# A graph layer on one core: index tables at the start, sort counting and the late repair moved between engines

### Which function is being tuned?

```python
h = jnp.maximum(_layernorm(x, axis=-1), 0.0)
# edge messages: source row of h beside the edge's attributes
m_in = jnp.concatenate([h[src], edge_attr], axis=1)
z = jax.nn.relu(m_in @ msg_w1 + msg_b1)
messages = z @ msg_w2 + msg_b2
aggregated = jax.ops.segment_sum(messages, dst, num_segments=100000)
# node update
u_in = jnp.concatenate([h, aggregated], axis=1)
u = jax.nn.relu(u_in @ upd_w1 + upd_b1)
out = x + u @ upd_w2 + upd_b2
```

### What does the change do?

The indices of the first two groups come in a load of their own (8 rows of sources, 8 of destinations), are transposed by one TensorE operation, and GpSimd starts 16 gathers from them before the order of the keys is known; if the keys prove unsorted they are gathered again. Node tile 0 is loaded from ScalarE's queue ahead of the weights. The counting of the sort, in its branch, is done by GpSimd and no longer by VectorE, which has no branch left. The casts and copies of `in_idx` go to ScalarE. The work for the scatter tables goes into group 0 (`end_rows`) and group 1 (`scatter_tables`) on VectorE, and its transposes into group 1 on TensorE. The split of the bias into three bf16 parts uses rows 0, 32 and 64. Layer norm of the first group takes the source tiles with the dense ones. The flag of the late repair is read in group 1, and its branch stands ahead of the last scatter.

```diff
+        raw = run[0][0:FIRST, 0:P].bitcast(i32)
+        rawf = run[0][0:FIRST, P:2 * P]
...
+            for n, d in enumerate((src, dst)):
+                sp.dma_start(raw[n * AHEAD * C:(n + 1) * AHEAD * C, :],
+                             d[0:AHEAD * GE].rearrange("(m p) -> m p", p=P)).then_inc(s_raw, 16)
...
-            load_x(0, 0)
...
+            sp.sem_inc(s_gathered, 1)
...
+            load_attr(0, 0)
+            load_x(GN, 1)
+            load_attr(GE, 1)
+            load_x(2 * GN, 2)
+            sp.wait_ge(s_mrow, 1)
+            sp.dma_start(mask_dram, mrow[:, :]).then_inc(s_mstore, 16)
+            sp.wait_ge(s_mstore, 16)
+            load_mask(0, 0)
+            load_mask(1, 1)
...
+            def first_gather(n, t, g, landed_sem):
+                for c in range(C):
+                    pool.indirect_dma_start(t[:, c, :], None, x,
+                                            bass.IndirectOffsetOnAxis(first_idx[:, n, g, c:c + 1], 0)).then_inc(landed_sem, 16)
+            pool.wait_ge(s_first, 1)
+            first_gather(0, xs[0], 0, s_xs0)
+            first_gather(1, xd[0], 0, s_src[0])
+            first_gather(0, xs[1], 1, s_src[1])
+            first_gather(1, xd[1], 1, s_src[1])
             pool.wait_ge(s_flag, 1)
             unsorted = pool.value_load(flags[0:1, 0:1])
             with pool.If(unsorted != 0):
...
+                    with pool.Fori(0, GE) as c:
+                        n = c * STEPS + 1
+                        pool.wait_ge(r_step[b], n)
+                        pool.tensor_tensor(out=cmp_a, in0=dst_f, in1=every(dkey[:, bass.ds(c, 1)]), op=ALU.subtract).then_inc(r_step[b], 1)
...
+                for g in range(AHEAD):
+                    pool.wait_ge(s_src[g], landed(g))
+                    for n, t in enumerate((xs[g], xd[g])):
+                        for c in range(C):
+                            pool.indirect_dma_start(t[:, c, :], None, x,
+                                                    bass.IndirectOffsetOnAxis(in_idx[:, g, n, c:c + 1], 0)).then_inc(s_again, 16)
...
-            pool.wait_ge(s_idx, 2)
-            for g in range(AHEAD):
-                gather(0, xs[g % R], g)
-                gather(1, xd[g % R], g)
-            pool.wait_ge(s_idx, 5)
+            pool.wait_ge(s_in_idx, 2)
...
+                if g == 1:
+                    pool.wait_ge(s_idx, 2)
+                    pool.wait_ge(s_late_flag, 1)
+                    late = pool.value_load(flags[0:1, 1:2])
                 if g > 0:
                     pool.wait_ge(v_oute, g)
                     pool.wait_ge(s_store[(g - 1) % R], 16 * ((g - 1) // R + 1))
                     scatter(g - 1, row_idx)
...
-            pool.wait_ge(v_oute, G)
-            pool.wait_ge(s_store[LAST % R], 16 * (LAST // R + Q))
             for k in range(R):
                 pool.wait_ge(s_scat[k], 16 * C * (LAST // R))
-            scatter(LAST, out_idx)
-            for k in range(R):
-                pool.wait_ge(s_scat[k], 16 * C * (LAST // R + (k == 0)))
-            pool.wait_ge(s_flag, 2)
-            late = pool.value_load(flags[0:1, 1:2])
             with pool.If(late != 0):
+                pool.wait_ge(s_store[LAST % R], 16 * (LAST // R + Q))
                 for k in range(R):
                     pool.wait_ge(s_keep[k], 16 * (LAST // R))
...
+            pool.wait_ge(v_oute, G)
+            pool.wait_ge(s_store[LAST % R], 16 * (LAST // R + Q))
+            scatter(LAST, out_idx)
+            pool.wait_ge(s_scat[LAST % R], 16 * C * (LAST // R + 1))
...
+            act.dma_start(xin[0][:, :, :], node_rows(x, 0)).then_inc(s_x[0], 16)
...
+            act.wait_ge(s_sorted_keys, 1)
+            nc.scalar.activation(sf, srow[:, :], ACT.Copy).then_inc(s_ends, 1)
+            nc.scalar.activation(df, d_cur, ACT.Copy).then_inc(s_ends, 1)
+            for n in range(2):
+                act.wait_ge(s_ends_ps, n + 1)
+                nc.scalar.activation(in_idx[:, :, n, :].rearrange("p g c -> p c g"),
+                                     bO[n][:, 0:C * G].rearrange("p (c g) -> p c g", c=C), ACT.Copy).then_inc(s_in_idx, 1)
+            root(0, slice(0, T + C))
...
+            norm_edges(0, 0, range(C))
...
+            nc.vector.memset(bias_parts[:, :], 0.0).then_inc(v_init, 1)
+            dve.wait_ge(s_raw, 32)
+            nc.vector.tensor_copy(rawf, raw).then_inc(s_rawf, 1)
+            dve.wait_ge(s_first_ps, 1)
+            nc.vector.tensor_copy(first_idx[:, :, :, :].rearrange("p n g c -> p (n g c)"), bT[1][:, 0:FIRST]).then_inc(s_first, 1)
+            nc.vector.memset(run[1][:, :], 0.0).then_inc(v_init, 1)
...
-            dve.wait_ge(s_flag, 1)
-            unsorted = dve.value_load(flags[0:1, 0:1])
-            with dve.If(unsorted != 0):
...
-            dve.wait_ge(s_sorted_keys, 1)
...
+            stats(0, range(T))
+            dve.wait_ge(s_sorted_keys, 1)
+            V_.tensor_tensor(out=first, in0=d_cur, in1=d_prev, op=ALU.not_equal).then_inc(s_firsts, 1)
+            dve.wait_ge(s_gathered, 1)
+            dve.wait_ge(s_xs0, C * 16)
+            stats(0, range(T, T + C)).then_inc(s_tiles_stats, 1)
+            src_tiles = slice(0, T + C)
+            ln_variance(0, 0, src_tiles)
...
+            norm(0, 0, 0)
+            norm(0, 0, 1)
+            V_.tensor_tensor(out=mrow[:, :], in0=d_cur, in1=d_prev, op=ALU.is_equal).then_inc(s_mrow, 1)
+            dve.wait_ge(s_firsts_ps, 1)
+            V_.tensor_copy(starts[:, :, :].rearrange("p g c -> p c g"),
+                           bE[:, 0:C * G].rearrange("p (c g) -> p c g", c=C)).then_inc(s_starts, 1)
+            dve.wait_ge(s_src[0], landed(0))
+            dst_tiles = slice(T + C, NT)
+            stats(0, range(T + C, NT)).then_inc(s_tiles_stats, 1)
+            ln_variance(1, 0, dst_tiles)
...
+            V_.tensor_copy(bias_parts[0:1, :], c2_hi[0:1, :]).then_inc(s_c2, 1)
+            V_.tensor_copy(bias_parts[32:33, :], c2_mid[32:33, :]).then_inc(s_c2, 1)
...
+            V_.tensor_copy(bias_parts[64:65, :], c2_rest2[64:65, :]).then_inc(s_c2, 1)
...
+            def end_rows():
+                V_.tensor_tensor(out=same_next, in0=d_cur, in1=d_next, op=ALU.is_equal).then_inc(s_idc, 1)
+                V_.tensor_scalar(bound[:, :], gidx[:, :], float(GN), float(GN), ALU.mult, ALU.add).then_inc(s_idc, 1)
+                V_.tensor_scalar(lastg[:, :], gidx[:, :], float(LAST), float(FAR), ALU.is_equal, ALU.mult).then_inc(s_idc, 1)
+                dve.wait_ge(s_idc, 4)
+                V_.tensor_scalar(bound[:, :], bound[:, :], float(NODE_LAST), lastg[:, 0:1], ALU.min, ALU.add).then_inc(s_idc, 1)
+                dve.wait_ge(s_ends, 2)
+                V_.scalar_tensor_tensor(out=wf, in0=same_next, scalar=float(FAR), in1=df,
+                                        op0=ALU.mult, op1=ALU.add).then_inc(s_idf, 1)
+                dve.wait_ge(s_idc, 5)
+                V_.tensor_scalar(bad, df, bound[:, 0:1], None, ALU.is_ge).then_inc(s_idc, 1)
+                dve.wait_ge(s_idc, 6)
+                V_.reduce_sum(bad_sum[:, 1:2], bad, axis=AX.X).then_inc(s_bad, 1)
+            def scatter_tables():
+                dve.wait_ge(s_idx_ps, 1)
+                V_.tensor_copy(out_idx[:, :, :].rearrange("p g c -> p c g"),
+                               bE[:, 0:C * G].rearrange("p (c g) -> p c g", c=C)).then_inc(s_idx, 1)
+                dve.wait_ge(s_late_ps, 1)
+                V_.tensor_copy(flags[0:1, 1:2], late_ps[0:1, :]).then_inc(s_late_flag, 1)
+                V_.tensor_scalar(skip[:, :], late_ps, 1.0, float(FAR), ALU.min, ALU.mult).then_inc(s_skip, 1)
+                dve.wait_ge(s_skip, 1)
+                V_.tensor_scalar(row_idx[:, :, :].rearrange("p g c -> p c g"),
+                                 bE[:, 0:C * G].rearrange("p (c g) -> p c g", c=C), skip[:, 0:1], None, ALU.add).then_inc(s_idx, 1)
...
+                if g == 0:
+                    end_rows()
+                if g == 1:
+                    scatter_tables()
...
+            pe.wait_ge(s_rawf, 1)
+            nc.tensor.transpose(bT[1][:, 0:FIRST], rawf, ident[0:FIRST, 0:FIRST]).then_inc(s_first_ps, 1)
...
+            pe.wait_ge(s_ends, 1)
+            index_columns(sf, bO[0]).then_inc(s_ends_ps, 1)
+            pe.wait_ge(s_ends, 2)
+            index_columns(df, bO[1]).then_inc(s_ends_ps, 1)
+            pe.wait_ge(s_v, 2)
+            pe.wait_ge(s_firsts, 1)
+            index_columns(first, bE).then_inc(s_firsts_ps, 1)
...
+                if g == 1:
+                    pe.wait_ge(v_oute, 1)
+                    pe.wait_ge(s_idf, 1)
+                    index_columns(wf, bE).then_inc(s_idx_ps, 1)
+                    pe.wait_ge(s_bad, 2)
+                    mm(late_ps, ones[0:G, :], bad_sum[:, 1:2], start=True, stop=True).then_inc(s_late_ps, 1)
...
+                    if g == 0:
+                        pe.wait_ge(s_starts, 1)
+                    if g == 1:
+                        pe.wait_ge(s_idx, 2)
+                        pe.wait_ge(s_late_flag, 1)
```

(143 more changed lines are left out.)

193 lines of the change are left out of this document (58 added, 135 removed).

### What does the profiler show before the change?

How to read it: one execution, slowest core, us unless ns; L and a number is a source line. 1 busy time by engine, 2 the same in 40 slices (tenths; PEclk the granted TensorE clock), 3 DMA queues, 4 the chain that set the end, 5 groups by cost and what they waited for, 6 DMA issues and landing times.

```text
span 811.0 us, 15723 instructions
## 1 busy us (share of the span) xinstructions
PE 749.1 (92%) x4288; PEld 554.1 (68%) x4337; DVE 717.1 (88%) x2745; ACT 637.6 (79%) x1426; POOL 588.1 (73%) x598
## 2 busy tenths in 40 slices
PE   1399999999999999999999999999999999999991
PEld 1277777777777777777777777766776677677761
DVE  4699999999999999999999899998898989899861
ACT  0388888888888888888888888887888778788870
POOL 1777777777777777777777777777777777777742
PEclk9899999999999999999999999999999999999996
DMA  5436567566566576566566567566656665665521
GB/s 194 130 117 221 180 231 231 191 236 235 187 240 237 187 247 230 191 240 240 192 237 235 184 242 234 192 223 229 211 181 242 231 193 210 230 228 181 191 105 55
DMA packets 75207, 166.01 MB, mean 205 GB/s; under 512 B 39361, under 2 KB 46796, under 8 KB 62708
## 3 DMA queue, kind: packets, MB, share of 16 engines
q1 hardware_dynamic: 54558, 128.46, 44.9%
q0 software_dynamic: 18816, 36.12, 15.1%
q10 hardware_dynamic: 1750, 0.46, 0.2%
HBM read 90.58 MB, written 76.86 MB: 206 GB/s over the span
## 4 chain that ended last, share of the span: by engine, by line
POOL 48%; issue 25%; PE 17%; DMA 4%; DVE 4%; POOLq 0%; ACT 0%; DVEq 0%; SPq 0%
POOL out_dram L396 18%; POOL xs L391 15%; POOL xd L391 15%; PE bO L887 4%; PE bP L875 4%; PE bT L866 3%; DMA xd<-in_x_dram,in_idx 1%; PE bM L931 1%; PE bE L887 1%; PE bP L917 1%; DVE st L561 1%; PE bM L933 1%; PE bP L920 1%; DMA out_dram<-xd,row_idx 1%; DMA out_dram<-xin 1%
## 5 line engine op out<-in xcount | busy, mean ns | idle before, releaser
L391 POOL DMA_INDIRECT xs<-in_x_dram,in_idx x196 | 192.9, 984 | 74.5 <-issue 58.8
L396 POOL DMA_INDIRECT out_dram<-xd,row_idx x192 | 193.3, 1007 | 70.8 <-issue 58.0
L391 POOL DMA_INDIRECT xd<-in_x_dram,in_idx x196 | 196.9, 1005 | 61.0 <-issue 57.9
L887 PEld LDWEIGHTS bO<-U,uT 128*128 128x128 f32 x1568 | 198.1, 192 | 25.4 <-issue 23.4
L887 PE MATMUL bO<-U,uT 128*128 128x128 f32 x1568 | 206.9, 275 | 0.0
L875 PE MATMUL bP<-hT,U1a 128*128 128x512 f32 x392 | 202.7, 599 | 0.0
L453 ACT ACTIVATE y<-xin,shift,rstd 128x128 f32<-128x128 f32 x343 | 158.4, 491 | 0.0
L561 DVE BATCH_NORM_STATS2 st<-xin 128x6 f32<-128x128 f32 x784 | 155.6, 271 | 0.0
L501 ACT ACTIVATE uT<-bP,c 128x512 f32<-128x512 f32 x196 | 133.2, 680 | 20.0 <-PE bP L875 20.0
L778 DVE TENSOR_TENSOR xin<-bO,xin 128x512 f32<-128x512 f32 x196 | 133.4, 680 | 12.4 <-PE bO L887 10.6
L705 DVE TENSOR_SCALAR y<-xin,mean,rstd 128x128 f32<-128x128 f32 x441 | 135.7, 359 | 5.5 <-DVE rstd L684 0.5
(11 more groups left out here) (106 smaller groups left out, 926.9 us busy)
## 6 DMA issues: line engine op xcount, KB each, us to landing
xin<-in_x_dram SPq DMA_DIRECT2D x49, 1024.0 KB
out_dram<-xin SPq DMA_DIRECT2D x48, 1024.0 KB, 4.1
erow_dram<-xd SPq DMA_DIRECT2D x48, 256.0 KB, 4.4
mask<-mask_dram SPq DMA_DIRECT2D x49, 128.0 KB
ea<-in_edge_attr_dram SPq DMA_DIRECT2D x49, 128.0 KB
xs<-in_x_dram,in_idx POOLq DMA_INDIRECT x196
xd<-in_x_dram,in_idx POOLq DMA_INDIRECT x196
out_dram<-xd,row_idx POOLq DMA_INDIRECT x192
```

Source lines behind the costliest of these rows:

```text
L391: pool.indirect_dma_start(t[:, c, :], None, x, bass.IndirectOffsetOnAxis(in_idx[:, g, n, c:c + 1], 0)).then_inc(s_src[g % R], 16)
L396: pool.indirect_dma_start(out, bass.IndirectOffsetOnAxis(table[:, g, c:c + 1], 0), xd[g % R][:, c, :], None, bounds_check=NODES - 1, oob_i ...
L887: last = mm(bank[:, c * D:(c + 1) * D], u[:, c, :], U2[:, :], start=not biased, stop=not biased or c == 3)
```

### What were the times without the change?

| | |
|---|---|
| median of 3 runs | 812.94 us (811.4 to 816.03) |
| the profiled execution | 812.64 us, its span 811.0 us |
| granted TensorE clock | 0.987 of full speed |
| TensorE busy | 749.1 us (92%) |
| VectorE busy | 717.1 us (88%) |
| ScalarE busy | 637.6 us (79%) |
| GpSimd busy | 588.1 us (73%) |
| chain that ended last | GpSimd 48%, issue 25%, TensorE 17%, DMA 4%, VectorE 4% |

### What was expected?

The prediction took GpSimd's gathers and scatters to bound the kernel from the first scatter on. From 812.9 us it took 5 us for an earlier first scatter and 2.5 us for a shorter end: 805.4 us, between 800.0 and 810.0 us.

### Did it help?

Run time stayed within half a per cent, up by 0.4%.

| | before | after |
|---|---|---|
| median, 20 runs each | 813.17 us (809.76 to 816.03) | 816.22 us (809.72 to 820.46) |
| ratio | | 1.004, 95% interval 1.0022 to 1.0059 |
| profiled execution, its span | 812.64 us, 811.0 us | 818.78 us, 817.0 us |
| granted TensorE clock | 0.987 | 0.993 |
| VectorE, GpSimd busy | 717.1, 588.1 us | 713.6, 593.7 us |

The changed kernel is slower by 0.4%. The profiled execution after lies 2.6 us above its median, so the two traces differ by more (6.0 us of span) than the medians (3.0 us).

The account below looks back on a forecast made before the run.

Parts of the forecast that it names:

- GpSimd bounds the kernel from the first scatter on: GpSimd's gathers and scatters, 12 a group, some 15.6 us; only an earlier first scatter or a shorter end moves the time.
- The pace stays: Groups behind the first scatter: the pace stays GpSimd's, each transfer about 1.0 us plus 0.3 us issue, some 15.6 us a group.
- The first scatter 5 us earlier: Start: first scatter, at 61.75 us before, waits for VectorE's tables from group 1, ready at about 56.5 us; gain 5 us.
- the 17.0 us of the estimate: VectorE's group 0: 14 us as before, plus 3 us for the work moved into it.
- near 28 us: VectorE's entry to group 0, at 42.55 us before: should come near 28 us, waiting less for the gathers' landing.
- 6 us: GpSimd's first gather, at 17.04 us before: estimated at 6 us with an index load of its own, 11 us earlier.
- the sum: Time to the scatter tables: 28 plus 14, 3 for moved work, 10 to group 1's addition, 1.5 of tables, about 56.5 us.
- The end 2.5 us shorter: End of the kernel: flag read and skipped branch go ahead of the last scatter, into GpSimd's wait; estimated gain 2.5 us.
- The prediction's way to the slower side: Start-up transfers crowd each other, tables come at 64 us, branch delays the last scatter: 817 us; chance of slower 0.04.

### Why was the prediction wrong?

The prediction gave 805.4 us, the kernel took 816.22 us. It argued that GpSimd's queue of transfers bounds the kernel from the first scatter on, that this scatter would start 5 us earlier, that the end would be 2.5 us shorter, and that the pace in between, the time that a group takes, would stay GpSimd's at some 15.6 us.

- **GpSimd bounds the kernel from the first scatter on: right.** With the scatter tables made ahead of group 0 the first scatter moved from 61.17 to 54.31 us, and the kernel went from 0.4% slower than before to 0.9% faster (806.74 us against 813.45 us, ratio 0.9906).
- **The pace stays: wrong, and the step that turned the sign.** The prediction took each gather and scatter at about 1.0 us, whatever VectorE does beside it. In the traces the 44 groups after the first scatter take 15.84 us each, 15.65 us before: +8.4 us. The cause is the lead of VectorE, the time from its addition to a group's edge rows to GpSimd's scatter of them. VectorE starts group 1 earlier while GpSimd stands idle ahead of the first scatter, so its lead is 13.3 us there (5.9 us before) and near its limit of some 18 us from group 6 on, not from group 24 on. At that lead its additions of two SBUF inputs lie two at a time over one of GpSimd's gathers of destination rows, and such a gather takes 1.28 us, not 0.95 us. Of GpSimd's 528 instructions in the 44 groups 52 were hit that strongly, in 36 of the groups; before, 40 in 29. The other additions lay over an instruction for less than 0.6 us, mostly one by itself, and cost almost nothing. Two kinds of run show it from both sides. With 8 us of useless work added to VectorE in group 1, which puts the lead back to 6.0 us, the changed kernel became 4.6 us faster (814.56 against 819.13 us on one chip), its pace went to 15.71 us and its GpSimd instructions above 1.10 us from 52 to 42. With the addition replaced by statistics instructions on the same tiles (the output bias is then left out on half of the node tiles) the long gathers all but vanished from both kernels, the paces were 15.42 (changed) and 15.39 us, and the times 800.95 and 800.02 us.
- The Trainium skill, page "GPSIMD Engine Reference", section "1. Specifications", states that GpSimd's SBUF interfaces are shared with VectorE, with contention from VectorE instructions that have two SBUF inputs or run in a two-port mode. By that rule only the addition `xin + c2` of VectorE's three large additions in a group should lengthen the gathers, and the trace agrees: 1.28 us with at least 0.6 us of it over them, 0.95 to 0.99 us under those that read PSUM. A two-port mode isn't shown by any run here.
- **The first scatter 5 us earlier: 0.6 us.** That it would wait for VectorE's scatter tables in group 1 was right, and group 0 took VectorE the 17.0 us of the estimate (31.73 to 48.73 us). Two terms were mis-sized. VectorE entered group 0 at 31.73 us, not near 28 us. Half of this is the first gather, which started at 7.79 us and not at 6 us. And the first source rows landed 6.3 us after their last gather was issued, so VectorE waited 5.37 us for them. Before, the corresponding landing took 6.7 us (from 26.56 us), so the node loads that the change has under way at that time need not be the reason. And GpSimd's first scatter came 1.3 us after the end of the table instruction (59.88 us), behind which it still reads the flag of the late repair; the sum had nothing for that. How much of the 1.3 us is the flag wasn't tested.
- **The end 2.5 us shorter: 1.3 us** behind the last scatter's last instruction (9.0 us before, 7.6 us after and in each other run built on the changed kernel). In the two traces the whole stretch from the scatter of group 44 is 1.8 us shorter.
- The prediction's way to the slower side gave 817 us, close to the time, but through tables that come at 64 us and a last scatter delayed by the branch. The tables came at 59.88 us and the end was shorter; the loss came in between. The closeness is luck.

The main cause of the measured outcome: the gains at both ends, 2.4 us in the traces, are outweighed by GpSimd's slower pace of +0.19 us a group, of which the run with the lead put back shows 0.13 us to come from VectorE's larger lead; with the addition of two SBUF inputs gone from both kernels 0.03 us are left. Counted by medians the loss of pace is smaller, 3.0 + 2.4 = 5.4 us or 0.12 us a group. Of the 8.4 us in the traces 6.1 us are longer instructions; some 2 us more went to waits of GpSimd's gathers for earlier scatters to land (5.3 us in six waits, 2.1 us in three before), which were not tested by themselves.

### What carries over to other kernels?

When one engine's queue sets the pace and another runs ahead of it, work out how far ahead it gets and what then lies side by side; an earlier start of the engine that doesn't bind can cost time. Before moving a table out of the start, ask which engine waits for its last entry: here the engine that bounds the kernel stood idle for 12.1 us ahead of its first scatter, and 5.3 us with the tables made in an idle gap of VectorE's start, which was worth about 1.3% against the changed kernel. And a VectorE instruction with two SBUF inputs beside GpSimd's indirect transfers has a second price, paid by GpSimd: nearly nothing where one of 0.41 us fell on a transfer, about 0.3 us where two did.

### What did the runs show of the hardware?

- An indirect transfer of 128 rows by 512 bytes keeps GpSimd for 0.95 to 1.00 us on average (gathers of destination rows 0.95, of source rows 0.97, scatters 1.00 us). A gather of destination rows with at least 0.6 us of VectorE's additions of two fp32 SBUF inputs over it took 1.13 to 1.40 us in the traces before and after; with less of them, mostly one addition, 0.97 and 0.98 us on average (51 and 62 gathers). The addition itself isn't slower: 0.41 us on average in both kernels. Replacing it, 4 instructions in each of 49 groups, took the kernel before from 813.45 to 800.02 us and the changed one from a ratio of 1.004 to 0.983, though the replacement keeps VectorE slightly longer (busy 726.5 us against 717.1 us, and 723.7 us against 713.6 us).
- The first two loads on SyncE's queue bring 8 rows of 512 bytes each, issued at 0.87 and 1.33 us; the second released VectorE 4.7 us after its issue, at 6.02 us, and the first gather was at 7.79 us.
